# Bias copies in all four output banks, rings of eight for edge rows, and a reordered start

**Profiler page.** One profiled execution on the slowest core, in us unless ns is written; L12 is line 12 of the kernel. 1 busy time (PEld: TensorE's weight loads), 2 busy tenths in 40 slices (PEclk: granted clock), 3 DMA queues, 4 the chain that ended last, 5 costly groups with the idle time before them and its releaser, 6 DMA issues.

```text
span 792.8 us, 15433 instructions
## 1 busy us (share of the span) xinstructions
PE 760.4 (96%) x4340; PEld 551.9 (70%) x4340; DVE 679.9 (86%) x2585; ACT 662.5 (84%) x1483; POOL 572.1 (72%) x599
## 2 busy tenths in 40 slices
PE   2899999999999999999999999999999999999992
PEld 1577777677767777776777776777677677767771
DVE  6889899889889988988998998898899889889951
ACT  4778888888988888898888888898888888988880
POOL 6767777777777777777777777777777777777432
PEclk9999999999999999999999999999999999999997
DMA  6547666665666676666566666657666665765521
GB/s 188 191 165 243 221 188 227 228 212 193 238 232 194 236 235 206 205 231 232 193 246 236 198 220 235 225 191 246 235 197 232 235 216 198 238 237 194 180 102 55
DMA packets 75262, 166.00 MB, mean 209 GB/s; under 512 B 39405, under 2 KB 46853, under 8 KB 62765
## 3 DMA queue, kind: packets, MB, share of 16 engines
q1 hardware_dynamic: 54924, 128.53, 46.4%
q0 software_dynamic: 18816, 36.12, 14.6%
q10 hardware_dynamic: 1440, 0.40, 0.3%
HBM read 90.59 MB, written 76.86 MB: 211 GB/s over the span
## 4 chain that ended last, share of the span: by engine, by line
PE 94%; DVE 2%; ACT 1%; DMA 1%; issue 1%; POOL 0%; ACTq 0%; POOLq 0%; DVEq 0%
PE bO L960 22%; PE bP L947 22%; PE bT L938 17%; PE bE L960 5%; PE bP L997 5%; PE bM L1016 5%; PE bP L1000 5%; PE bM L1014 5%; PE bO L954 3%; PE bM L938 1%; PE bE L954 1%; PE bM L1012 1%; DMA b<-in_L_gnn_msg_b_dram 1%; DVE st L699 1%; POOL out_dram L506 0%
## 5 line engine op out<-in xcount | busy, mean ns | idle before, releaser
L506 POOL DMA_INDIRECT out_dram<-xd,row_idx x192 | 191.4, 997 | 82.5 <-issue 58.8
L501 POOL DMA_INDIRECT xs<-in_x_dram,in_idx x188 | 182.5, 970 | 57.3 <-issue 57.0
L501 POOL DMA_INDIRECT xd<-in_x_dram,in_idx x188 | 177.6, 945 | 57.3 <-issue 52.4
L960 PEld LDWEIGHTS bO<-U,uT 128*128 128x128 f32 x1568 | 195.2, 192 | 31.1 <-issue 23.7
L960 PE MATMUL bO<-U,uT 128*128 128x128 f32 x1568 | 209.1, 276 | 0.0
L947 PE MATMUL bP<-hT,U1a 128*128 128x512 f32 x392 | 205.2, 605 | 2.6 <-ACT hT L556 2.6
L619 ACT ACTIVATE uT<-bP,c 128x512 f32<-128x512 f32 x196 | 133.8, 683 | 54.9 <-PE bP L947 54.9
L852 DVE TENSOR_TENSOR xin<-bO,xin 128x512 f32<-128x512 f32 x196 | 134.2, 685 | 33.6 <-PE bO L960 33.6
L561 ACT ACTIVATE y<-xin,shift,rstd 128x128 f32<-128x128 f32 x344 | 159.9, 494 | 0.0
L699 DVE BATCH_NORM_STATS2 st<-xin 128x6 f32<-128x128 f32 x784 | 155.9, 276 | 2.6 <-DMA xin<-in_x_dram 2.6
L769 DVE TENSOR_SCALAR y<-xin,mean,rstd 128x128 f32<-128x128 f32 x440 | 128.9, 360 | 5.1
(11 more groups left out here) (109 smaller groups left out, 922.4 us busy)
## 6 DMA issues: line engine op xcount, KB each, us to landing
xin<-in_x_dram SPq DMA_DIRECT2D x49, 1024.0 KB
out_dram<-xin SPq DMA_DIRECT2D x48, 1024.0 KB, 4.3
erow_dram<-xd SPq DMA_DIRECT2D x48, 256.0 KB
ea<-in_edge_attr_dram SPq DMA_DIRECT2D x49, 128.0 KB
mask<-mask_dram SPq DMA_DIRECT2D x49, 128.0 KB, 3.2
out_dram<-xd,row_idx POOLq DMA_INDIRECT x192
xs<-in_x_dram,in_idx POOLq DMA_INDIRECT x188
xd<-in_x_dram,in_idx POOLq DMA_INDIRECT x188
```

The costliest lines, as they stand in the source:

```text
L501: pool.indirect_dma_start(t[:, c, :], None, x, bass.IndirectOffsetOnAxis(in_idx[:, g, n, c:c + 1], 0)).then_inc(s_src[g % R], 16)
L506: pool.indirect_dma_start(out, bass.IndirectOffsetOnAxis(table[:, g, c:c + 1], 0), xd[g % R][:, c, :], None, bounds_check=NODES - 1, oob_i ...
L960: last = mm(bank[:, c * D:(c + 1) * D], u[:, c, :], U2[:, :], start=False, stop=c == 3, skip_group_check=seeded)
```

**Timings so far.**

| | before |
|---|---|
| time, median of three runs | 795.48 us |
| profiled execution, own time | 794.61 us |
| profiled execution, span | 792.8 us |
| TensorE busy | 760.4 us (96%) |
| VectorE busy | 679.9 us (86%) |
| ScalarE busy | 662.5 us (84%) |
| GpSimd busy | 572.1 us (72%) |
| share of TensorE in the chain that ended last | 94% |
| DMA, mean | 209 GB/s |

**Reference program.**

```python
def reference(x, src, dst, edge_attr, msg_w1, msg_b1, msg_w2, msg_b2, upd_w1, upd_b1, upd_w2, upd_b2):
    # x: (100000, 128), src, dst: (25000,), dst is sorted; edge_attr: (25000, 64), all float32
    h = relu(layernorm(x))
    m = relu(concat([h[src], edge_attr], axis=1) @ msg_w1 + msg_b1) @ msg_w2 + msg_b2
    agg = segment_sum(m, dst, 100000)
    u = relu(concat([h, agg], axis=1) @ upd_w1 + upd_b1) @ upd_w2 + upd_b2
    return x + u
```

**Change tried.**

- All four quarters get their bias by a copy into the bank: quarters 0 and 1 from ScalarE, quarters 2 and 3 from VectorE. The `bias` products on `bO` remain for the two banks of the first group alone; the one on the edges' bank `bE` stays. VectorE does the copies behind `add_out` 0 (after the variance) and behind `add_out` 1, which now stands ahead of the norms of tiles 2 and 3; ScalarE's new copy stands among its norms.
- TensorE transposes the next group's first quarter after the edges' output, no longer before it.
- The rings of edge rows (`xs`, `xd`) have eight slots in place of four, and gathers run four groups ahead in place of two.
- The mean comes from one operation, not from a sum and a scaling, so a chain of the layer norm has 11 counted steps, not 12.
- In the fill, a square root on one element (`root_one`) stands at the start of ScalarE's list. Most of the splitting of the biases and the copy to `starts` go to ScalarE, the index work goes ahead of the first norms, and six tiles of the second group's statistics are taken early.

```diff
-    LN = 12
+    LN = 11
+    RE, EDGE_AHEAD = 8, 4
+    EARLY = 6
...
-        xs = [sb(f"xs{s}", [P, C, D]) for s in range(R)]
-        xd = [sb(f"xd{s}", [P, C, D]) for s in range(R)]
+        xs = [sb(f"xs{s}", [P, C, D]) for s in range(RE)]
+        xd = [sb(f"xd{s}", [P, C, D]) for s in range(RE)]
...
             for g in range(G):
-                n, old = g + AHEAD, g + AHEAD - R
+                n, old = g + EDGE_AHEAD, g + EDGE_AHEAD - RE
...
+            act.wait_ge(s_ident, 2)
+            nc.scalar.activation(root_one[:, :], ones[0:1, 0:1], ACT.Sqrt)
...
+            nc.scalar.activation(c2_hi[:, :], c2[0:NB, :], ACT.Copy).then_inc(s_c2, 1)
...
+                if g > 0:
+                    act.wait_ge(v_out, Q * g - 1)
+                    nc.scalar.activation(quad_of(bO[0]), c2_quad, ACT.Copy).then_inc(a_seed, 1)
                 norm_tiles(s, k % R, range(T - 4, T - 3))
...
-                V_.tensor_tensor(out=st_sum[:, j], in0=st[:, j, 1], in1=st[:, j, 4], op=ALU.add).then_inc(s_ln, 1)
                 dve.wait_ge(s_ln, n + 1)
                 V_.tensor_tensor(out=st_dd[:, j], in0=st_dif[:, j], in1=st_dif[:, j], op=ALU.mult).then_inc(s_ln, 1)
+                V_.scalar_tensor_tensor(out=mean[s][:, j], in0=st_dif[:, j], scalar=0.5, in1=st[:, j, 4],
+                                        op0=ALU.mult, op1=ALU.add).then_inc(s_ln, 1)
                 dve.wait_ge(s_ln, n + 3)
-                V_.tensor_scalar(mean[s][:, j], st_sum[:, j], 0.5, None, ALU.mult).then_inc(s_ln, 1)
...
                 add_out(g, k % R, 0)
                 if more:
                     ln_variance(g + 2, 1 - s)
+                seed(g, 2)
...
+                add_out(g, k % R, 1)
+                seed(g, 3)
+                if more:
                     norm(g + 1, (k + 1) % R, 0, 2)
-                add_out(g, k % R, 1)
-                if more:
                     norm(g + 1, (k + 1) % R, 1)
                     norm(g + 1, (k + 1) % R, 2)
...
                 if more:
                     add_out(g, k % R, 3)
-                    seed(g + 1, 0)
...
-                wait(pe, v_seed, g)
+                wait(pe, a_seed, 2 * g - 1)
                 output(bO[0], uT[0], g > 0).then_inc(p_out, 1)
...
-                wait(pe, a_seed, g)
+                wait(pe, a_seed, 2 * g)
                 output(bO[1], uT[1], g > 0).then_inc(p_out, 1)
-                pe.wait_ge(v_out, Q * g + 1)
-                bias(bO[0], g)
+                pe.wait_ge(v_seed, 2 * g + 1)
                 pe.wait_ge(a_u, Q * g + 3)
                 update(g, 3, hT[1])
-                output(bO[0], uT[2], False).then_inc(p_out, 1)
-                if more:
-                    pe.wait_ge(s_y, (Q - 1) * g + 4)
-                    transposed(bT[0], quarter(1 - s, 0)).then_inc(p_hT, 1)
+                output(bO[0], uT[2]).then_inc(p_out, 1)
...
                 if more:
                     update_edges()
-                pe.wait_ge(v_out, Q * g + 2)
-                bias(bO[1], g)
+                    pe.wait_ge(s_y, (Q - 1) * g + 4)
+                    transposed(bT[0], quarter(1 - s, 0)).then_inc(p_hT, 1)
+                pe.wait_ge(v_seed, 2 * g + 2)
                 pe.wait_ge(a_u, Q * g + 4)
-                output(bO[1], uT[3], False).then_inc(p_out, 1)
+                output(bO[1], uT[3]).then_inc(p_out, 1)
```

More of the change, by code:

```diff
@@ L58, in bass_preln_gnn @@
     AHEAD = 2
+    RE, EDGE_AHEAD = 8, 4
     assert 2 * DE == P and C == 4 and T == 16 and 8 < TV < 12
-    assert G == -(-EDGES // GE) and LAST % R == 0
+    assert G == -(-EDGES // GE) and LAST % RE == 0 and RE % R == 0
     NODE_LAST = NODES - GN
@@ L113, in bass_preln_gnn @@
         pad = sb("pad", [1, 2])
+        root_one = sb("root_one", [1, 1])
         xin = [sb(f"xin{s}", [P, T, D]) for s in range(R)]
@@ L134, in bass_preln_gnn @@
         st = sb("st", [P, NT, 6])
-        st_sum, st_dif = sb("st_sum", [P, NT]), sb("st_dif", [P, NT])
+        st_dif = sb("st_dif", [P, NT])
         st_q, st_dd, st_v = sb("st_q", [P, NT]), sb("st_dd", [P, NT]), sb("st_v", [P, NT])
@@ L176, in bass_preln_gnn @@
         s_mask = [sem(f"s_mask{s}") for s in range(2)]
-        s_src = [sem(f"s_src{s}") for s in range(R)]
+        s_src = [sem(f"s_src{s}") for s in range(RE)]
         s_store = [sem(f"s_store{s}") for s in range(R)]
-        s_keep = [sem(f"s_keep{s}") for s in range(R)]
-        s_scat = [sem(f"s_scat{s}") for s in range(R)]
+        s_keep = [sem(f"s_keep{s}") for s in range(RE)]
+        s_scat = [sem(f"s_scat{s}") for s in range(RE)]
         s_late, s_back = sem("s_late"), sem("s_back")
@@ L195, in bass_preln_gnn @@
         v_seed, a_seed = sem("v_seed"), sem("a_seed")
-        s_c2 = sem("s_c2")
+        s_c2, s_parts = sem("s_c2"), sem("s_parts")
         p_hT, p_ea, p_hs, p_hd = sem("p_hT"), sem("p_ea"), sem("p_hs"), sem("p_hd")
@@ L230, in wait, with filled @@
                 eng.wait_ge(s, count)
-        def filled(i, k, slots):
-            return (R // slots) * i + k // slots + 1
+        def filled(i, k, slots, period=R):
+            return (period // slots) * i + k // slots + 1
         def landed(g):
-            return 2 * C * 16 * (g // R + 1) - (C * 16 if g % R == 0 else 0)
+            return 2 * C * 16 * (g // RE + 1) - (C * 16 if g % RE == 0 else 0)
         def node_rows(t, base):
@@ L329, in _ @@
             load_attr(GE, 1)
+            sp.wait_ge(s_xs0, C * 16)
+            load_x(GN, 1)
             sp.wait_ge(s_mrow, 1)
             sp.dma_start(mask_dram, mrow[:, :]).then_inc(s_mstore, 16)
-            sp.wait_ge(s_xs0, C * 16)
-            load_x(GN, 1)
             sp.wait_ge(s_mstore, 16)
@@ L345, in step @@
             def step(i, k):
-                g = R * i + k
+                g = RE * i + k
                 static = isinstance(g, int)
                 if not static or g > 0:
-                    keep_rows(g - 1, (k - 1) % R)
+                    keep_rows(g - 1, (k - 1) % RE)
                 if not static or g + 3 <= LAST:
                     if not static or g > 0:
-                        sp.wait_ge(s_store[(k - 1) % R], 16 * filled(i, k - 1, R))
+                        sp.wait_ge(s_store[(k - 1) % R], 16 * filled(i, k - 1, R, RE))
                     load_x(NODE_LAST if static and g + 3 == LAST else (g + 3) * GN, (k + 3) % R)
@@ L365, in last_step @@
                 last_before = (LAST - 1) % R
-                keep_rows(LAST - 1, last_before)
+                keep_rows(LAST - 1, (LAST - 1) % RE)
                 sp.wait_ge(s_store[last_before], 16 * filled(0, LAST - 1, R))
@@ L371, in last_step @@
                                  xin[k][:, 4 * q:4 * q + 4, :]).then_inc(s_store[k], 16)
-            for k in range(R):
[L374 to L382, removed]
+            for k in range(RE):
+                step(0, k)
+            with sp.Fori(1, LAST // RE - 1) as i:
+                for k in range(RE):
+                    step(i, k)
+            for k in range(RE):
+                step(LAST // RE - 1, k)
+            last_step()
+            for k in range(RE):
+                sp.wait_ge(s_keep[k], 16 * (LAST // RE))
+            for k in range(R):
                 sp.wait_ge(s_store[k], 16 * (LAST // R + Q * (k == 0)))
@@ L501, in gather @@
                     pool.indirect_dma_start(t[:, c, :], None, x,
-                                            bass.IndirectOffsetOnAxis(in_idx[:, g, n, c:c + 1], 0)).then_inc(s_src[g % R], 16)
+                                            bass.IndirectOffsetOnAxis(in_idx[:, g, n, c:c + 1], 0)).then_inc(s_src[g % RE], 16)
             def scatter(g, table):
                 for c in range(C):
-                    pool.indirect_dma_start(out, bass.IndirectOffsetOnAxis(table[:, g, c:c + 1], 0), xd[g % R][:, c, :], None,
-                                            bounds_check=NODES - 1, oob_is_err=False).then_inc(s_scat[g % R], 16)
+                    pool.indirect_dma_start(out, bass.IndirectOffsetOnAxis(table[:, g, c:c + 1], 0), xd[g % RE][:, c, :], None,
+                                            bounds_check=NODES - 1, oob_is_err=False).then_inc(s_scat[g % RE], 16)
             pool.wait_ge(s_in_idx, 2)
+            for n in range(AHEAD, EDGE_AHEAD):
+                gather(0, xs[n], n)
+                gather(1, xd[n], n)
             for g in range(G):
-                n, old = g + AHEAD, g + AHEAD - R
+                n, old = g + EDGE_AHEAD, g + EDGE_AHEAD - RE
                 if n < G:
@@ L515, in _ @@
                         pool.wait_ge(s_ye, 2 * old + 1)
-                    gather(0, xs[n % R], n)
+                    gather(0, xs[n % RE], n)
                     if old >= 0:
-                        pool.wait_ge(s_scat[n % R], 16 * C * (old // R + 1))
-                        pool.wait_ge(s_keep[n % R], 16 * (old // R + 1))
-                    gather(1, xd[n % R], n)
+                        pool.wait_ge(s_scat[n % RE], 16 * C * (old // RE + 1))
```

(122 more changed lines are left out.)

11 lines of the change are left out of this document (removed).

**Forecast.** The prediction took TensorE to bound the steady part: 0.76 us a group saved, about 0.25 given back, 0.5 left over 49 groups, about 25 us; with 3 us of the fill, 795.5 - 25 - 3, about 767 us, range 756 to 784.

**Effect.** New time over old: 0.991, so faster.

| | before | after |
|---|---|---|
| time, median of four runs | 794.95 us | 787.32 us |
| profiled execution, own time | 794.61 us | 787.08 us |
| profiled execution, span | 792.8 us | 785.2 us |
| TensorE / VectorE / ScalarE busy | 96% / 86% / 84% | 95% / 90% / 88% |
| share of TensorE in the chain that ended last | 94% | 93% |

The ratio is 0.991, with a 95% interval of 0.9896 to 0.9925: faster by 7.6 us, where 28 us were forecast.

A forecast was written before the change was run, and what follows sets the result against it.

The forecast's parts named there:

- two products taken off TensorE save 0.76 us a group: Steady part: two bias products on the output banks, 0.379 us each, leave TensorE, saving 0.76 us a group.
- the table load of the fill: In the fill: a table load of 1.28 us in front of the first root goes early.
- Room on ScalarE and VectorE, 0.25 us given back: Steady part: the added copies leave 0.3 and 0.5 us of room; fixed-order waits cost about 0.25 us a group.
- The fill, 3 us: In the fill: VectorE's bias splitting and index work leaves the path and a table load goes early; 3 us taken.
- The deeper rings, worth next to nothing: Edge gathers: deeper rings gain next to nothing, since no wait of TensorE is on a gather.
- Slower, through VectorE's chain: Steady part: the extra copy delays running sum and shift, period 15.6 us, near 803 us; chance of slower 0.07.

**Why the prediction was wrong.**

The time went the way that was forecast, but by 7.6 us, not 28: 787.32 us lies above the range of 756 to 784 us.

**The main cause.** A group's time was not set by TensorE's amount of work but by a loop of waits through three engines, and the products that the change takes off TensorE filled waits in it. What shortened the loop was ScalarE's earlier root: alone it brought the kernel before from 794.58 to 782.53 us. ScalarE's new copy then held up the next result that TensorE waits for, and took 12 us back: without that copy the changed kernel took 775.27 us.

**The step that failed: two products taken off TensorE save 0.76 us a group, "all of it on the bounding engine".** TensorE was busy for all of a window of 16.00 us and made 94% of the chain, yet it did not bound. The kernel before with the two products left out and nothing in their place took 794.77 us beside 794.43 us: they were worth nothing. What set the time was this loop: TensorE's first product for quarter 2 (`update` 2), ScalarE's relu on it (`uT`) and, behind it in ScalarE's list, the square root of the variances (the root), VectorE's reciprocal and shift, which wait for the root, ScalarE's normalised source rows (`ys`) and its `uT` of quarter 3, TensorE's output of quarter 3, and from there TensorE's list up to the next `update` 2, in 15.33 us. Without the products `update` 3 and output 3 waited instead, and were drawn longer: 0.22 + 1.02 us became 0.14 + 1.10 us.

**The same step was mis-sized even as a price.** The 0.379 us of the row is one product's duration; in the chain a product took 0.21 to 0.22 us, because the next one overlaps it. That agrees with the Trainium skill, "TensorE: Matmul & The Clock Gate", section "Step-by-step: what each phase is for", which gives about 216 ns from one product of 512 columns to the next. The Trainium skill, "Perfetto Trace Analysis", section "Identifying the Most-Contended Engine", warns that the busy share of products is no good measure of how close TensorE is to its limit, since they are pipelined. Here too the busy share misled, for another reason: products that wait were drawn longer, and without the two products the window still showed 15.80 us of 16 busy.

**What was not counted: the root.** The change lets ScalarE take the root ahead of `uT` of quarter 2. The prediction saw only the table load of the fill. VectorE's wait of 0.41 us for the root was in the trace of the kernel before and lay in the loop; with that order alone the kernel before took 12 us less, more than the whole change gained. So that the direction came out right is in part luck.

**Room on ScalarE and VectorE, 0.25 us given back: right in size, wrong in place.** The forecast gave this back for waits among the three engines and named VectorE's two copies. These cost little or nothing: without both the changed kernel took 786.25 us. (Whether they cost something in a kernel without the wait for `hdT`, described next, was not tried.) ScalarE's new copy was the one that cost. It stands in a list of 10.25 us from `ys` to `hdT` (the edges' target rows after ScalarE's relu), which has only a short gap, and delays `hdT`: TensorE's weight load for the product on `hdT` waited 16.7 us for it in 20 groups, and 6.3 us without the copy, and the product took 1.12 us in place of 0.86. Without that copy the changed kernel took 775.27 us; with the copy kept and `hdT` moved one norm tile earlier it took 774.84 us. A busy share (14.02 us of 16 for ScalarE before) says how much an engine works, not whether its next result is the one waited for. That the size came out as given back is luck: it was no sum of such waits.

**The sum by what was measured**, in periods (the time from one group to the next): 15.33 us before; 15.08 with the root alone; 14.88 with root, copies for products, and no wait for `hdT`; 15.15 in the changed kernel. So -0.25 for the root, about -0.20 for the products and the rest of the reordering once the loop was open, +0.27 for ScalarE's copy: -0.18, where the forecast had -0.76 for the products and +0.25. The middle term compares kernels that differ in more than the products and is an estimate. The chains of waits put it on one product: the one ahead of output 3 was worth its 0.22 us, while the one ahead of `update` 3 still filled a wait (1.12 us with it, 1.13 us without).

**The fill, 3 us: right in size, in part for another reason.** The first instruction of `bM` (the edges' sums on TensorE) in the second group came at 45.81 us, not 48.77. The table load gave little: the first root came 0.30 us earlier, and the same instruction in the first group 0.47 us later (28.96 us, not 28.49). The gain lies behind that. The 2.96 us are of one execution each. With the new start the instruction also came at 45.18 us (VectorE's copies left out), 46.01 us (`hdT` earlier) and 47.28 us (ScalarE's new copy left out), with the old start also at 48.51 us (the two products left out), so the size is known to a microsecond or two.

**The deeper rings, worth next to nothing: right for the steady part, wrong for the end.** With rings of four put back the period stayed at 15.15 us, and the stretch from the last scatter to the end fell from 11.53 to 8.65 us; in the kernel before it was 8.58 us. So the gain of the fill was spent at the end of the kernel.

**Slower, through VectorE's chain:** did not occur; VectorE was busy for 15.3 of 16 us in the fastest of the kernels, which took 774.84 us.

**What to carry to other kernels.**

When an engine looks full, compare each of its steps in the chain with its like: here a product of 1.02 us among products of 0.86 us was waiting, and work put into that wait was free. Leaving the work out, with nothing in its place, tests it. Before pricing work that leaves an engine, follow the waits the other way round, from VectorE and ScalarE. If each waits for the next and the last for the first, the loop sets the time, and a short instruction moved within it (here a root of 0.21 us, worth 12 us in all) can be worth more than longer ones taken out beside it. Place new work on an engine behind the result that closes the loop.

**What the runs showed of the hardware.**

A TensorE product that waits is counted as busy: with 0.43 us of products a group taken out and no time gained, the page had only 0.20 us more idle time in 16 us. The chain's lengths showed the wait, the busy share did not. In the window from 412 to 428 us the granted clock was 1.00 in every kernel traced, the upper of its two levels (2.4 GHz), so none of this is the clock. And the stretch from the start of the last scatter to the end, in which no further instruction is recorded, is no constant: it was 8.57 to 8.65 us in four kernels with rings of four and 11.52 to 11.54 us in four with rings of eight. What in the deeper rings makes it longer stays open.
